# A selective-scan block on eight cores: reordered front, sums six pairs behind, last states summed by TensorE, x1 statistics ahead of the last y

## The edit

The front is put in another order: the `w_ff` transfer waits for the remaining input weights, ScalarE does its taps, silus and absolutes in another order with all signs behind them, VectorE takes the taps tile by tile, GpSimd makes `masked_ident` and `diag_d`, `neg_mean_w` is one column that is broadcast, and two of the ternary turns move into the loop. GpSimd's third diagonal moves ahead of the loop, and the row operations of the gate from group 1 to group 3. The sums run six pairs behind, y is taken at step 10 of a tile. The adds of the last eight states on VectorE are gone: TensorE sums them, with group 14 weighted in two halves. TensorE turns the early tiles of x1 before it sums the last four pairs, and VectorE takes their statistics before the last y.

```diff
 SCAN_LAG = 4
-SUM_LAG = 8
+SUM_LAG = 6
 WEIGHT_LAG = 3
 DVE_GROUPS = (3, 7, 11, 15)
-LATE_GROUPS = 2
-LATE_SLOTS = [group % WEIGHTED_RING for group in range(GROUPS - LATE_GROUPS, GROUPS)]
-LATE_ADDS = LATE_GROUPS - 1 + GN.bit_length()
-PE_PAIRS = PAIRS - LATE_GROUPS * PG
-RESIDUAL_AT = (9, 13)
+SPLIT_GROUP = GROUPS - 2
+FEED_LATE_AT = PAIRS - 5
+TURN_X1_AT = PAIRS - 4
+RESIDUAL_AT = (8, 12)
 ROWS_ORDER = (("b", 0), ("b", 1), ("c", 0), ("b", 2), ("b", 3), ("c", 1), ("c", 2), ("c", 3))
-RSTD_AT = 1
-POOL_GATE_AT = (8, 10)
+RSTD_AT = 3
+POOL_GATE_AT = (7, 9)
...
 NEWTON = 4
-WARM_UP, KEEP_WARM = 6, 4
+WARM_UP, KEEP_WARM, WARM_TO_X_DBL = 6, 4, 7
 EARLY = slice(0, (ET - 1) * P)
...
 ACT_SLOT = {"exponent": 6, "logarithm": 7, "own_delta": 11, "copy_duT": 14}
-DVE_SLOT = {"log_max": 7, "delta": 8, "du": 9, "reach": 9, "take_y": 14}
-
-ACT_FIRST = {"own_delta": 1, "seed": 2, "ternary": {7: 2, 10: 3}}
-SIGMOID_AT = (19, 21, 23, 26)
+DVE_SLOT = {"log_max": 7, "delta": 8, "du": 9, "reach": 9, "take_y": 10}
+
+ACT_FIRST = {"own_delta": 1, "seed": 2, "ternary": {3: 1, 7: 2, 11: 3}}
+SIGMOID_AT = (14, 16, 18, 20)
 DVE_FIRST = {"diagonal": 1}
-PE_FIRST = {"ternary": {2: (2, (2, 3)), 5: (3, (0, 1, 2, 3))}}
+PE_FIRST = {"ternary": {1: (1, (2, 3)), 2: (2, (0, 1)), 3: (2, (2, 3)), 5: (3, (0, 1, 2, 3))}}
+TAP_ORDER = ((0, 1), (0, 2), (0, 3), (1, 1), (1, 2), (1, 3), (2, 1), (2, 2), (3, 1), (2, 3), (3, 2), (3, 3))
 PE_SLOT = {"project_dt": 2, "turn_du": 7}
-FEED_AT = (29, 33)
+FEED_AT = (26, 29)
...
-        neg_mean_w = sb("neg_mean_w", [P, ET, P])
+        neg_mean_w = sb("neg_mean_w", [P, ET])
...
         first_duT = decay[:, DECAY_RING - 1, 0:BEFORE]
-        ternary_banks = [start[:], decay[:, 0, :]] + [y_sum[:]] * 2
+        ternary_banks = [start[:]] + [y_sum[:]] * (ET - 1)
         fed_banks = [proj[:], early_drive[:, 0, :]]
...
-        s_late = sem("s_late")
...
             sp.dma_start(w_dt[2 * DS:, :], w_dt_h).then_inc(ld_w_dt, 16)
+            sp.wait_ge(ld_w_rest, 16)
             sp.dma_start(w_ff[:], w_ffn.rearrange("(e p) i -> p e i", p=P)).then_inc(ld_ff, 16)
...
                     return
-                pool.wait_ge(s_scan, PG * (group + 1))
                 if et == 0:
                     pool.wait_ge(ld_c[g], 16)
-                slot = weighted[:, group % WEIGHTED_RING]
-                pool.tensor_tensor(slot, slot, c_rows[:, g * GN:(g + 1) * GN, :],
-                                   ALU.mult).then_inc(s_pool_weighted, 1)
+                for first, last in ((0, PN), (PN, GN)) if group == SPLIT_GROUP else ((0, GN),):
+                    pool.wait_ge(s_scan, PG * group + last // PN)
+                    slot = weighted[:, group % WEIGHTED_RING, first:last, :]
+                    pool.tensor_tensor(slot, slot, c_rows[:, g * GN + first:g * GN + last, :],
+                                       ALU.mult).then_inc(s_pool_weighted, 1)
...
+            pool.wait_ge(ld_small, 16)
+            pool.tensor_scalar(masked_ident[:], ident, mask[:, 0:1], None, ALU.mult).then_inc(s_mask, 1)
             for e in range(ET):
-                pool.wait_ge(s_ternary, e + 1)
-                pool.tensor_scalar(neg_mean_w[:, e, :], ones[:, 0:P], row_sum[:, e:e + 1], -1.0 / DI, ALU.mult,
-                                   ALU.mult).then_inc(s_neg_mean, 1)
+                pool.tensor_scalar(diag_d[:, e, :], ident, d_skip[:, e:e + 1], None, ALU.mult).then_inc(s_diag_d, 1)
+            pool.wait_ge(s_ternary, ET)
+            pool.tensor_scalar(neg_mean_w[:], row_sum[:], -1.0 / DI, None, ALU.mult).then_inc(s_neg_mean, 1)
             pool.wait_ge(s_b_copied, 1)
             pool.wait_ge(s_mask, 1)
-            diagonal(0)
-            diagonal(1)
+            for g in range(NG - 1):
+                diagonal(g)
             for group in range(GROUPS + WEIGHT_LAG):
                 if group == RSTD_AT:
-                    diagonal(2)
                     gate_rstd()
...
             act.preload_act_table_set("silu_and_others")
-            for e in range(ET - 1):
-                tap(e)
+            tap(0)
+            tap(1)
+            silu_u(0)
+            tap(2)
+            silu_u(1)
+            tap(3)
             absolute(0)
-            tap(ET - 1)
-            silu_u(0)
-            for e in range(1, ET):
-                absolute(e)
-            silu_u(1)
+            absolute(1)
             silu_u(2)
-            sign(0)
+            absolute(2)
             silu_u(3)
-            for e in range(1, ET):
+            absolute(3)
+            for e in range(ET):
                 sign(e)
...
-            for k in range(2):
-                copy_ternary(k)
+            copy_ternary(0)
             copy_duT(0)
...
                 else:
-                    pe.wait_ge(s_pool_weighted, by_pool(group + 1))
+                    split = int(group == SPLIT_GROUP and pair % PG == PG - 1)
+                    pe.wait_ge(s_pool_weighted, by_pool(group + 1) + split)
                 for i in range(PN):
                     last = pe.matmul(y_sum[:, 0:OWN], ident, weighted[:, group % WEIGHTED_RING, pair % PG * PN + i, :],
-                                     start=False, stop=((p == NP - 1 or pair == PE_PAIRS - 1) and i == PN - 1))
+                                     start=False, stop=(p == NP - 1 and i == PN - 1))
                 last.then_inc(s_summed, 1)
...
-                if k == ET - 1:
+                if k > 1 and blocks[0] == 0:
                     pe.wait_ge(s_ternary_copied, k)
...
                     if k == 0:
-                        pe.wait_ge(s_neg_mean, e + 1)
-                    last = pe.matmul(turned, neg_mean_w[:, e, :], ident, start=False, stop=True)
+                        pe.wait_ge(s_neg_mean, 1)
+                    last = pe.matmul(turned, neg_mean_w[:, e:e + 1].broadcast_to([P, P]), ident, start=False, stop=True)
                 if blocks[-1] == ET - 1:
...
             last.then_inc(s_x_proj, 1)
-            keep_warm(y_sum, KEEP_WARM)
+            keep_warm(y_sum, WARM_TO_X_DBL)
             pe.wait_ge(s_x_dbl, 1)
...
             turn_ternary(0, range(ET))
-            turn_ternary(1, range(ET))
-            turn_ternary(2, (0, 1))
+            turn_ternary(1, (0, 1))
             turn_du(0)
-            for pair in range(PE_PAIRS + SUM_LAG):
+            for pair in range(PAIRS + SUM_LAG):
                 et, p = pair // NP, pair % NP
...
                     pe.wait_ge(s_diag_d, ET)
+                if pair - SUM_LAG == FEED_LATE_AT:
+                    pe.wait_ge(s_x1T_late, 1)
+                    feed(0, ET - 2)
+                if pair - SUM_LAG == TURN_X1_AT:
+                    pe.wait_ge(s_x1T_late, 1)
+                    pe.wait_ge(s_started, GROUPS)
+                    for t in range(TT):
+                        for e in range(ET - 1):
+                            turn_x1(t, e)
+                    feed(1, 0)
                 if pair >= SUM_LAG:
...
-            pe.wait_ge(s_x1T_late, 1)
-            pe.wait_ge(s_started, GROUPS)
-            for t in range(TT):
-                for e in range(ET - 1):
-                    turn_x1(t, e)
-            feed(0, ET - 2)
-            for e in range(ET - 1):
-                feed(1, e)
+            feed(1, 1)
             pe.wait_ge(s_x1T_late, 2)
...
                 turn_x1(t, ET - 1)
-            for t in range(TT):
-                feed_last(t)
+            feed_last(0)
+            feed(1, 2)
+            feed_last(1)
...
-            def add_late():
-
-                first, second = [weighted[:, slot] for slot in LATE_SLOTS]
-                dve.wait_ge(s_pool_weighted, by_pool(GROUPS))
-                dve.wait_ge(s_dve_weighted, by_dve(PAIRS))
-                dve.tensor_tensor(first, first, second, ALU.add).then_inc(s_late, 1)
-                states = GN
-                while states > 1:
-                    states //= 2
-                    dve.wait_ge(s_late, (GN // states).bit_length() - 1)
-                    dve.tensor_tensor(first[:, 0:states, :], first[:, 0:states, :], first[:, states:2 * states, :],
-                                      ALU.add).then_inc(s_late, 1)
-
             def add_residual(et):
...
             def take_y(et):
-                if et == ET - 1:
-                    add_late()
-                dve.wait_ge(s_summed, min(NP * (et + 1), PE_PAIRS))
+                dve.wait_ge(s_summed, NP * (et + 1))
                 dve.wait_ge(s_gate, et // 2 + 1)
-                source = y_sum[:, 0:OWN]
-                if et == ET - 1:
-                    source = y[:, et, :]
-                    dve.wait_ge(s_late, LATE_ADDS - 1)
-                    dve.tensor_tensor(source, y_sum[:, 0:OWN], weighted[:, LATE_SLOTS[0], 0, :], ALU.add).then_inc(s_late, 1)
-                    dve.wait_ge(s_late, LATE_ADDS)
-                dve.tensor_tensor(y[:, et, :], source, gate[:, et, BEFORE:], ALU.mult).then_inc(s_y, 1)
```

(21 more changed lines are left out.)

## What the kernel has to compute

```
x   (4, 512, 512),  ctx_1024 (4, 512, 256),  everything f32
z = layernorm(x)                                  # gate, per row of x, over 512
xin = einsum("ed,bld->bel", in_proj_w, ctx)       # DI = 512 channels, L = 512
u = silu(causal_conv1d(xin, conv_w, 4 taps) + conv_b)
dt_lo, Bm, Cm = split(einsum("ke,bel->bkl", x_proj_w, u))      # 16, 16, 16 rows
delta = softplus(dt_proj_w @ dt_lo + dt_proj_b);  A = -exp(A_log)
state = state * exp(delta * A) + (delta * u) * Bm  # scan over L, 16 states per channel
y = (sum_n state_n * Cm_n + D * u) * silu(z)
x = x + swapaxes(y, 1, 2)
q = sign(w) * (|w| > 0.7 * mean|w|)               # ternary weight, 512 x 512
out = x + layernorm(x) @ q.T + bias
```

## Where the time went without the edit

| | |
|---|---|
| time, median of 3 runs | 129.59 us (129.55 to 129.81) |
| the profiled execution | 129.25 us, span of its slowest core (core 2) 127.5 us |
| spans of the 8 cores | 122.3 to 127.5 us |
| VectorE busy | 105.5 us (83% of the span) |
| TensorE busy | 103.0 us (81%) |
| ScalarE busy | 85.4 us (67%) |
| GpSimd busy | 82.7 us (65%) |
| granted TensorE clock, core 2 | 0.943 of full speed on average |

### Profiler output for the unedited kernel

How to read it: one execution, slowest core, us unless ns; L and a number is a source line. 1 busy time by engine, 2 the same in 40 slices (tenths; PEclk the granted TensorE clock), 3 DMA queues, 4 the chain that set the end, 5 groups by cost and what they waited for, 6 DMA issues and landing times. The chain is left out here.

```text
span 127.5 us, 1542 instructions; the slowest of 8 cores (122.3 to 127.5 us)
## 1 busy us (share of the span) xinstructions
PE 103.0 (81%) x414; PEld 71.6 (56%) x414; DVE 105.5 (83%) x275; ACT 85.4 (67%) x197; POOL 82.7 (65%) x52
## 2 busy tenths in 40 slices
PE   6937989998897437899958999986799899699540
PEld 6503454477656425686835786864578678475210
DVE  2040399989969499979879999999999999999992
ACT  4020389996999708999997999980999897201030
POOL 0000000694398999999986999996999985475030
PEclk9996899999999995589997799999999999999998
DMA  4989700028999984000000000000000000000004
GB/s 129 174 196 303 244 18 0 0 28 111 282 163 234 418 225 123 0 0 0 5 0 0 0 3 0 0 3 0 0 0 3 5 0 3 0 0 0 0 0 165
DMA packets 3947, 9.03 MB, mean 71 GB/s; under 512 B 305, under 2 KB 1233, under 8 KB 3938
## 3 DMA queue, kind: packets, MB, share of 16 engines
q1 hardware_dynamic: 3938, 8.93, 27.5%
HBM read 8.37 MB, written 0.56 MB: 70 GB/s over the span
## 5 line engine op out<-in xcount | busy, mean ns | idle before, releaser
L624 PE MATMUL early_drive<-diag_b,duT 128*128 128x256 f32 x128 | 36.4, 412 | 12.0 <-DVE early_decay L803 10.0
L325 POOL TENSOR_TENSOR drive<-du,b_rows 128x1024 f32<-128x1024 f32 x16 | 38.6, 2428 | 4.8 <-DMA b_rows<-bc_scratch 3.8
L624 PEld LDWEIGHTS early_drive<-diag_b,duT 128*128 128x128 f32 x128 | 24.7, 202 | 19.9 <-DVE early_decay L803 9.8
L454 ACT ACTIVATE early_decay<-reach,a_pos 128x256 f32<-128x256 f32 x64 | 31.5, 495 | 0.0
L468 ACT ACTIVATE decay<-own_delta,a_pos 128x256 f32<-128x256 f32 x64 | 29.4, 462 | 2.3 <-DVE weighted L824 1.7
L338 POOL TENSOR_TENSOR weighted<-weighted,c_rows 128x1024 f32<-128x1024 f32 x12 | 28.3, 2358 | 3.9 <-DVE weighted L824 3.8
L644 PE MATMUL y_sum<-weighted,small 128*128 128x256 f32 x112 | 29.7, 392 | 0.0
L824 DVE TENSOR_TENSOR_SCAN weighted<-decay,drive 128x512 f32<-128x512 f32 x24 | 29.2, 1217 | 0.0
L803 DVE SCALAR_TENSOR_TENSOR early_decay<-early_decay,early_drive 128x256 f32<-128x256 f32 x64 | 25.6, 411 | 2.2 <-PE early_drive L624 1.1
L644 PEld LDWEIGHTS y_sum<-weighted,small 128*128 128x128 f32 x112 | 21.7, 197 | 5.4 <-issue 1.7
L375 POOL TENSOR_SCALAR neg_mean_w<-ones,row_sum 128x128 f32<-128x128 f32 x4 | 2.7, 688 | 23.1 <-DVE abs_w L913 23.1
(11 more groups left out here) (119 smaller groups left out, 145.3 us busy)
## 6 DMA issues: line engine op xcount, KB each, us to landing
b_rows<-bc_scratch SPq DMA_DIRECT2D x4, 512.0 KB, 11.8
c_rows<-bc_scratch SPq DMA_DIRECT2D x4, 512.0 KB, 14.8
w_ff<-in_w_ffn SPq DMA_DIRECT2D x1, 1024.0 KB, 10.8
gate<-in_rows SPq DMA_DIRECT2D x1, 1024.0 KB, 13.3
w_and_ctx<-in_w_and_ctx SPq DMA_DIRECT2D x2, 320.0 KB, 3.4
x1T<-in_xT SPq DMA_DIRECT2D x1, 512.0 KB, 18.5
out<-x1b SPq DMA_DIRECT2D x2, 256.0 KB, 2.1
w_and_ctx<-in_w_and_ctx SPq DMA_DIRECT2D x1, 384.0 KB, 8.1
```

What stands on the lines that cost most here:

```text
L325: pool.tensor_tensor(drive[:, group % DRIVE_RING], du[:, et % 2, BEFORE:].unsqueeze(1).broadcast_to([P, GN, OWN]), b_rows[:, g * GN:(g + 1 ...
L454: act.activation(early_decay[:, k % EARLY_RING, :], reach[:, et % 2, :], ACT.Exp, scale=a_pos[:, et, n:n + 1]).then_inc(s_early_decay, 1)
L624: last = pe.matmul(early_drive[:, pair % 2, c * PN * P:(c + 1) * PN * P], duT[:, et % 2, c, :], diag_b[:, g, c, j:j + PN, :].rearrange("p ...
```

## Timing with the edit

The edit cost 3.8% of the run time.

The changed kernel takes 134.28 us (median of 4 runs, 134.07 to 134.87), the kernel before 129.57 us in runs on the same chip: a ratio of 1.038 (95% interval 1.033 to 1.042), slower by 4.7 us. Some executions are slow, part of the cores showing a lower clock; the ratios leave these out, and so can differ a little from the quotient of two medians. The spans of the cores are 126.4 to 132.6 us, where they were 122.3 to 127.5; five cores lie above 130 us and three at 126.4 to 127.1.

What follows compares the result with a forecast made beforehand. The prediction took VectorE to bound the scan loop, its start depending on the front. Gains of 2.0 (front), 1.0 (first tile) and 2.8 us (tail) made 5.8 us off 129.59, about 123.8 us, range 121.6 to 126.4.

Steps and rivals of the forecast that it cites:

- The front: Before the scan loop: holding back w_ff brings projections about 2.3 us forward, later signs cost about 1.1; 2.0 us gain.
- The first tile: First tile of the loop: GpSimd's third diagonal and row operations leave the place ahead of the second drive; net 1 us gain.
- part of this is given back: First tile: TensorE needs the first weighted group before early drives VectorE wants at about 49 us; net gain 1 us.
- From there on the loop is full on VectorE, no change: Loop after the first tile: VectorE is fully busy, so no change in time was expected.
- The tail: After the last weighting: TensorE replaces VectorE's adds, last statistics end near 119.2 instead of 122.04 us; 2.8 us gain.
- the end of the sums: Tail: TensorE was to sum the last pair by about 116.6 us, after the last weighting (115.09 + 0.69).
- The way to the other side: Every tile: waiting for GpSimd's weightings stalls early drives, while later signs delay x_dbl; near 130.2 us, chance 0.05 for slower.

## Review

### Why the prediction failed

**The main cause.** In the first tile TensorE takes its first sum of states in iteration 6 of the loop instead of 8, in program order ahead of the next early drive (which VectorE needs for its start states) and the turn of du (the transpose that ScalarE copies to `duT`). The product that it sums is made by GpSimd, and ends only at 48.0 us. TensorE stood 3.6 us, VectorE 5.4 us for the early drive, ScalarE 6.2 us for the turned du; between the starts of groups 2 and 3, 12.0 us passed instead of 4.2. With only the first four sums moved back from iterations 6 to 9 to iterations 8 and 9 the kernel's ratio to the one before fell from 1.038 to 0.992 (5.9 us). The wait for the last ternary copy moved with them; put back alone into iteration 6 it left the time at 128.25 us, where it had been 128.17 (the kernel before took 128.48 and 128.88 us on these two chips). With two such early sums put into the kernel before, and the rest of it as it was, that kernel rose by 1.9% (interval 0.8 to 3.0%), or 2.5 us.

Why 2.5 us there and 5.9 us here? The traces of the two slowest cores tell a good part of it. In both, the weighting ends at 48.0 us and the early drive behind the sum starts at 49.9. But with the new front VectorE had come further: it started group 2 at 44.9 us, against 47.4 in the kernel before with two early sums, and so it stood 5.4 us for that early drive instead of 2.9. Behind that it waited 2.65 us more for ScalarE, which had the gate to centre first, instead of 0.7. VectorE's lead of 2.5 us was lost, since the weighting ended no earlier.

**The front: forecast 2.0 us, and it came.** The estimate was that holding back the transfer of `w_ff` until the remaining input weights are in brings these about 2.3 us forward, and that the sign operations now ahead of `x_dbl` give 1.1 us back. The projection of the second tile started at 8.06 instead of 10.29 us, x_dbl was copied at 21.60 instead of 24.11, and the first group started at 34.05 instead of 37.35 on the slowest cores. Over the eight cores the median of that start went from 35.9 to 34.1 us, a gain of 1.8 us. The projections from 8.06 on also ran faster (the first eight instructions took 3.70 us instead of 5.40), which the forecast had named as possible. Which part of the new front gave what, no run divides.

**The first tile: forecast a net gain of 1 us, and this is the step that failed.** From the start of group 0 to that of group 3 the slowest core took 22.85 us instead of 16.70: 6.15 us lost where 1.0 was to be won. The wait of VectorE for the second drive (1.77 us) did go, and group 2 started 4.9 us earlier than before. The forecast said that part of this is given back, since TensorE needs the weighted group before the early drives that VectorE wants. The conflict was seen and priced at about 0.8 us (1.77 less the net 1), by the overlap alone. The runs showed three things in its place. First, the weighting ended 2.4 us earlier than before (48.0 instead of 50.4), but TensorE came for it nearly 10 us earlier (at 44.5; before, the first sum ran at 54.25). On the slowest core GpSimd waited 2.74 us for the third group of `b_rows`, and the row operations of the gate (1.9 us) had only been moved from the place ahead of the second drive to that ahead of the fourth, so that they still came before the weighting. The cores tell of the wait for `b_rows` too: the three whose `b_rows` came in time (at most 0.2 us of waiting) have 7.8 to 8.6 us between groups 2 and 3 and spans of 126.4 to 127.1 us, the five others (3.4 to 5.2 us of waiting) 11.0 to 12.5 us and 130.8 to 132.6 us. On core 3, one of the three, the waits of 30 to 58 us are

```profile
ACT duT L447 <- PE proj L609: 2.3, 1, 2.3
...
DVE early_decay L809 <- PE early_drive L626: 1.7, 1, 1.7
```

Second, what stands behind a blocked instruction counts, not only the one that is late: with the early drive the turn of du was held, and ScalarE, also in order, stopped its early decays for it. The Trainium skill, TensorE: Matmul & The Clock Gate, Step-by-step: what each phase is for, says that "The MATMULs themselves stay in program order" while weight loads may be pulled ahead. The trace agrees: the early drive, whose inputs were there since 43.6 us, started at 49.9, 1.9 us behind a sum that had started at 48.05. Third, the four activations that centre the gate had been moved to the same step; VectorE waited 2.65 us behind them, and still 1.86 us with the lag at eight and y at step 14 again, where groups 2 and 3 were 5.7 us apart on every core, 1.5 us more than before. That these 1.5 us are the centring's is read from the trace; it was not run alone.

**"From there on the loop is full on VectorE, no change": this failed as well, by less.** With y at step 10, the skip matmul of the next tile waits for y while VectorE still has the du and reach of the tile after to make. In the timeline after, 86 to 98 us:

```profile
93.39 0.46 DVE L856 TENSOR_TENSOR y<-y_sum,gate 128x256 f32<-128x256 f32 x1
...
93.90 1.22 PE L634 MATMUL y_sum<-u,diag_d 128*128 128x256 f32 x2 [1.81 <-DVE y L856]
...
94.92 1.91 PE L647 MATMUL y_sum<-weighted,small 128*128 128x256 f32 x4
...
96.62 1.91 PE L626 MATMUL early_drive<-diag_b,duT 128*128 128x256 f32 x4
```

TensorE waited 1.81 us for y in the second and again in the third tile, its matmuls then came at half pace, and the following group started 6.2 us behind instead of 4.0 (groups 10 to 11 on the slowest cores). From group 6 to 11 the eight cores lost 2.3 to 3.8 us. With lag eight and y at step 14 the kernel took 126.18 us, ratio 0.979, against 0.992 with only the first sums moved; the 1.7 us between them belong to lag and step together, and no run divides them.

**The tail: forecast 2.8 us, measured 1.7 us.** From the start of the last group to the end of the span it was 15.8 us, and then 14.1 us. The mechanism was right: the adds of VectorE are gone and its early statistics run (122.50 to 123.78) while TensorE sums. The mis-sized term is the end of the sums. It was taken to be 0.8 us after the last weighting; but TensorE stands behind with the turns of x1 and two feeds, starts the last four pairs at 121.59 and needs 3.6 us for them, so y waits until 125.24, 2.7 us after the last weighting ended.

**The way to the other side was named, as the unlikely case.** It said that the shorter lag would stall the early drives in every tile, at 130.2 us, with a chance of 0.05. For GpSimd's weightings it stalls them almost only in the first tile (from 58 us on TensorE waited 1.0 to 1.5 us in all for a weighting), but there it costs several microseconds at once.

### What to carry to other kernels

An in-order engine that serves two consumers passes on every wait of the first to the second: before moving an instruction earlier in its queue, find the end of what it waits for on the slowest core, and then list all that stands behind it, as far as the engines that stop in turn. Test a shorter lag of a software pipeline on its first tile, where the producer may still wait for a transfer; that it pays from then on was not shown here, as lag six and y at step 10 still cost about 1.7 us with the first sums moved back. A faster stage in front is lost if the engine that it frees only runs into the same wait sooner, as VectorE did here. Where several reorderings come in one change, time them apart: here lag and step of y took 6%, and the rest of the change together was worth 2.1%.

### What the runs showed of the hardware

TensorE's granted clock was lower behind these waits: on the slowest core 0.50 from 48 to 52 us, behind the wait for the weighting, and 0.73 from 74 to 78 and 0.50 from 94 to 98 us, behind the two waits for y. Windows of the changed kernel, core 1 (stretch, us, busy us and instructions of PE, PEld, DVE, ACT and POOL, then the granted clock, DMA share, GB/s):

```profile
44.00:48.00 4.00, 0.47 (x2) 0.07 (x1) 2.53 (x7) 2.07 (x6) 4.00 (x3) 0.68 0.74 165
48.00:52.00 4.00, 3.95 (x10) 3.13 (x11) 0.06 (x1) 0.00 (x0) 4.00 (x2) 0.50 0.12 35
```

From 44 to 48 us TensorE ran 0.47 us of matmuls; from 48 to 52 us the clock was 0.50 (1.2 of 2.4 GHz), and the four matmul instructions of the early drive took 1.91 us instead of 1.03. The blocked sum and the early drive behind it took 3.8 us from 48.05 on; at the full clock it would be about 1.9 us (an estimate, from the early drive and the sum at 53.02 and 53.89 us, 1.03 us each and 0.87 us apart). So some 1.9 of the 5.4 us for which VectorE stood are the clock's. It is no cause by itself: the kernel before, core 2, has the same 0.50 in the same place, with VectorE busy throughout:

```profile
44.00:48.00 4.00, 1.10 (x4) 0.68 (x4) 3.97 (x10) 0.56 (x2) 4.00 (x2) 1.00 0.92 256
48.00:52.00 4.00, 2.98 (x7) 2.11 (x8) 3.92 (x14) 3.41 (x10) 4.00 (x3) 0.50 0.29 87
```

The Trainium skill, TensorE: Matmul & The Clock Gate, What's actually happening, puts it that the throttled state is the default and activity releases it. The rows agree as to activity: TensorE was busy 3.95 of the 4 us from 48 to 52, and from 52 to 56 us its clock was 0.97.
